# Transposing adj in 32x32 blocks on VectorE, with parametric ReLU scores on ScalarE and half of the alpha products on GpSimd

## What was changed

The transposes of adj leave TensorE. Adj is loaded by four transfers a batch into a layout in which 32x32 block transposes on VectorE give the transposed tile (tensor `at`, in SBUF); they stand between the steps that take hop 1 out of PSUM. To match it, rows are numbered (p t) instead of (t p) in x, out and the tiles of sources. The scores were one VectorE operation on two copies of si (one scaled by 0.2 on ScalarE); now each is one parametric ReLU on ScalarE, from PSUM with sj as its bias, and the exponential follows without a bias. The alpha products of tiles 2 and 3 go to GpSimd. x stays in SBUF in four slots, so its copy for the residual goes; the split transposed x has two slots. The loops over pairs of batches are unrolled, and the warm-up ahead of the first products is 26 products of 512 columns instead of 19 transposes. Wv is loaded on ScalarE's queue; bk and bv are loaded earlier on GpSimd's. Features B have 258 columns instead of 260.

```diff
-WARM_UPS_X = 12
-WARM_UPS_W = 7
+WARM_UPS = 26
...
+    WB = D + 2
+    SJ, SI = D, D + 1
+    Q = 32
+    NQ = P // Q
+    NB = N // Q
     LAST = batch(B - 1)
     EARLY = NT // 2
+    X_SLOTS = 4
+    POOL_ALPHAS = NT // 2
+    DVE_ALPHAS = NT - POOL_ALPHAS
     assert N == 4 * P and D == 2 * P and HOPS == 3 and B % 2 == 0
...
-        adj_ps = psum("adj_ps", [P, 2, 512])
+        si_ps = psum("si_ps", [P, 512])
         xt_ps = psum("xt_ps", [P, 2, 512])
+        warm_ps = psum("warm_ps", [P, 512])
...
-        x_in = sb("x_in", [P, 2, NT, D])
-        x_res = sb("x_res", [P, 2, NT, D])
-        a_in = sb("a_in", [P, 2, NT, N])
-        xt_high = sb("xt_high", [P, DT, N], F32R)
-        xt_low = sb("xt_low", [P, DT, N], F32R)
+        x_in = sb("x_in", [P, X_SLOTS, NT, D])
+        a_blk = sb("a_blk", [P, 2, NB, N // NQ])
+        xt_high = sb("xt_high", [P, 2, DT, N], F32R)
+        xt_low = sb("xt_low", [P, 2, DT, N], F32R)
+        at = sb("at", [P, NT, N])
         xw0 = sb("xw0", [P, 2, NT, WB])
         xw1 = sb("xw1", [P, NT, D])
...
-        x_d = x.rearrange("b (t p) d -> b p t d", p=P)
...
+        a_d = adj.rearrange("b (k r) (q f) -> b q r k f", r=Q, q=NQ)
+        x_d = x.rearrange("b (p t) d -> b p t d", t=NT)
+        out_d = out.rearrange("b (p t) d -> b p t d", t=NT)
+        wk_d = Wk.rearrange("k (t p) e -> k p t e", t=DT)
+        wv_d = Wv.rearrange("(t p) e -> p t e", t=DT)
...
+        def alphas_made(engine, n, j):
+            if j < DVE_ALPHAS:
+                after(engine, dve_alpha_made, DVE_ALPHAS * n.at + j + 1)
+            else:
+                after(engine, pool_alpha_made, POOL_ALPHAS * n.at + j - DVE_ALPHAS + 1)
+        def before_of(n):
+            return Batch(n.at - 1, n.pair, n.slot)
+        def next_to(b, step):
+            return batch(b + step) if 0 <= b + step < B else None
         block = ctx.enter_context(nc.Block())
...
             def load_a(n):
-                sp.dma_start(a_in[:, n.slot], a_d[n.at]).then_inc(a_loaded[n.slot], 16)
-            def replace(n):
-                m = Batch(n.at + 2, n.pair + 1, n.slot)
-                sp.wait_ge(adj_turned, NT * (n.at + 1))
-                load_a(m)
-                sp.wait_ge(xt_turned, DT * (n.at + 1))
-                sp.wait_ge(res_kept, n.at + 1)
-                load_x(m)
+                for q in range(NQ):
+                    sp.dma_start(a_blk[q * Q:(q + 1) * Q, n.slot], a_d[n.at, q]).then_inc(a_loaded[n.slot], 16)
+            def next_a(b):
+                sp.wait_ge(adj_turned, NT * (b.at + 2))
+                load_a(batch(b.at + 3))
+            def next_x(b):
+                sp.wait_ge(y_made, NT * (b.at + 1))
+                load_x(batch(b.at + X_SLOTS))
...
+                    mm = pe.transpose(si_ps[:, t * P:(t + 1) * P],
                                       xw0[:, n.slot, t, SI:SI + 1].to_broadcast([P, P]), ident[:, :])
                 mm.then_inc(si_spread, 1)
-            def turn_adj(n, j):
-                if j == 0:
-                    pe.wait_ge(a_loaded[n.slot], 16 * (n.pair + 1))
-                after(pe, alpha_made[j % 2], 2 * n.at + j // 2)
-                for t in range(NT):
-                    mm = pe.transpose(adj_ps[:, j % 2, t * P:(t + 1) * P],
-                                      a_in[:, n.slot, t, j * P:(j + 1) * P], ident[:, :])
-                mm.then_inc(adj_turned, 1)
...
-            def warm_up(transposes):
-                for _ in range(transposes):
-                    pe.transpose(adj_ps[:, 0, 0:P], ident[:, :], ident[:, :])
+                pe.matmul(warm_ps[:, 0:D], ones[:, :], bk_rows[:, :], start=True, stop=True).then_inc(bias_summed, 1)
+            def warm_up(products):
+                pe.wait_ge(warm_made, 1)
+                for _ in range(products):
+                    pe.matmul(warm_ps[:, :], warm[:, 0:P], warm[:, :], start=True, stop=True)
             def iteration(b, n=None, m=None):
                 hop1(b, 0)
...
                 hop1(b, 2)
                 hop1(b, 3)
                 if n:
-                    for t in range(NT - 1):
+                    for t in range(NT):
                         features_a(n, t)
-                        turn_adj(n, t)
-                    features_a(n, NT - 1)
-                if m:
-                    turn_x(m, 0)
-                    turn_x(m, 1)
-                if n:
-                    turn_adj(n, NT - 1)
-                if b is LAST:
+                        if m and t >= NT - DT:
+                            turn_x(m, t - NT + DT)
+                if b == LAST:
                     for sources in (range(NT // 2), range(NT // 2, NT)):
                         hop2(b, 0, sources)
                         hop2(b, 1, sources)
-                for t in range(2 if b is LAST else 0, NT):
+                for t in range(2 if b == LAST else 0, NT):
                     hop2(b, t)
                     if m:
                         features_b(m, t)
+            warm_up(WARM_UPS)
             pe.wait_ge(ident_made, 1)
-            warm_up(WARM_UPS_X)
             turn_x(FIRST, 0)
             turn_x(FIRST, 1)
             sum_bias()
-            warm_up(WARM_UPS_W)
             pe.wait_ge(w0_split, 1)
             pe.wait_ge(folded_split, 1)
...
-            def slope_si(n):
-                act.wait_ge(si_spread, n.at + 1)
-                act.mul(si_slope[:, :], si_rows(n), SLOPE).then_inc(si_sloped, 1)
+            def leaky(n, j):
+                if j == 0:
+                    act.wait_ge(si_spread, n.at + 1)
+                alphas_made(act, before_of(n), j)
+                act.activation(expo[:, j, :], si_ps[:, :], ACT.Prelu, bias=xw0[:, n.slot, j, SJ:SJ + 1],
+                               alpha=SLOPE).then_inc(leaky_done, 1)
             def exponential(n, j):
-                act.wait_ge(scores_made, NT * n.at + j + 1)
-                act.activation(expo[:, j, :], expo[:, j, :], ACT.Exp,
-                               bias=xw0[:, n.slot, j, SJ:SJ + 1]).then_inc(expo_done, 1)
+                act.wait_ge(leaky_done, NT * n.at + j + 1)
+                act.activation(expo[:, j, :], expo[:, j, :], ACT.Exp).then_inc(expo_done, 1)
             def high_alpha(n, j):
-                act.wait_ge(alpha_made[j % 2], 2 * n.at + j // 2 + 1)
+                alphas_made(act, n, j)
                 act.copy(alpha_high[:, n.slot, j, :], alpha[:, j, :]).then_inc(alpha_high_made, 1)
...
-            def keep_residual(n):
-                act.wait_ge(x_loaded[n.slot], 16 * (n.pair + 1))
-                after(act, y_made, NT * (n.at - 1))
-                act.copy(x_res[:, n.slot], x_in[:, n.slot]).then_inc(res_kept, 1)
             def iteration(b, n=None, m=None, last=None):
                 high_g1(b, 0)
-                if n:
-                    slope_si(n)
                 high_g1(b, 1)
                 if n:
+                    leaky(n, 0)
+                    leaky(n, 1)
                     exponential(n, 0)
                 high_g1(b, 2)
                 if n:
+                    leaky(n, 2)
                     exponential(n, 1)
                 high_g1(b, 3)
                 if n:
+                    leaky(n, 3)
+                    exponential(n, 2)
                     high_g2(n, 0)
-                    exponential(n, 2)
+                    exponential(n, 3)
                     high_g2(n, 1)
-                    exponential(n, 3)
                     high_alpha(n, 0)
                     high_g2(n, 2)
                     high_alpha(n, 1)
...
                     high_x(m, 0)
                     high_x(m, 1)
                 if n:
-                    high_alpha(n, NT - 2)
-                    high_alpha(n, NT - 1)
-                    keep_residual(n)
+                    high_alpha(n, 2)
+                    high_alpha(n, 3)
                 if last:
                     normalise(last)
...
         @block.vector
         def _(dve):
+            def turn_adj(n, j):
+                if j == 0:
+                    dve.wait_ge(a_loaded[n.slot], 16 * NQ * (n.pair + 1))
+                alphas_made(dve, before_of(n), j)
+                dve.transpose(at[:, j, :].rearrange("p (t m) -> p m t", t=NT),
+                              a_blk[:, n.slot, :, j::NT]).then_inc(adj_turned, 1)
             def low_x(m, dt):
                 dve.wait_ge(xt_high_made, DT * m.at + dt + 1)
-                dve.tensor_tensor(xt_low[:, dt, :], xt_ps[:, dt, :], xt_high[:, dt, :].bitcast(F32),
+                dve.tensor_tensor(xt_low[:, m.slot, dt, :], xt_ps[:, dt, :], xt_high[:, m.slot, dt, :].bitcast(F32),
                                   ALU.subtract).then_inc(xt_split, 1)
...
-            def score(n, j):
-                if j == 0:
-                    dve.wait_ge(si_sloped, n.at + 1)
-                    after(dve, alpha_made[0], 2 * n.at)
-                    after(dve, alpha_made[1], 2 * n.at)
-                dve.scalar_tensor_tensor(out=expo[:, j, :], in0=si_slope[:, :],
```

(229 more changed lines are left out.)

39 lines of the change are left out of this document (13 added, 26 removed).

## What the kernel has to compute

```python
Xw = X @ Wv + bv
sj = Xw @ aw[:d, 0]
si = Xw @ aw[d:, 0]
e = jax.nn.leaky_relu(sj[:, None, :] + si[:, :, None] + ab[0], negative_slope=0.2)
alpha_matrix = A * jnp.exp(e)
transition = alpha_matrix / (jnp.sum(alpha_matrix, axis=-1, keepdims=True) + 1e-12)
for k in range(3):
    H = H + Xk @ Wk[k] + bk[k]
    Xk = jnp.einsum('bij,bjd->bid', transition, Xk)
out = _layernorm(X + relu(H), axis=-1)
```

## The kernel as it stood

| | before |
|---|---|
| time, median of 3 runs (lowest to highest) | 392.16 us (391.44 to 392.19) |
| span of the profiled execution | 391.4 us |
| TensorE matmul (PE) busy | 377.2 us, 96% of the span |
| TensorE weight load (PEld) busy | 354.1 us, 90% |
| VectorE (DVE) busy | 298.7 us, 76% |
| ScalarE (ACT) busy | 217.8 us, 56% |
| GpSimd (POOL) busy | 157.9 us, 40% |
| chain of waits that ended last | PE 93%, DVE 4%, DMA 2% |
| transfers | 35.18 MB, 25.9% of the 16 DMA engines' time on the main queue |

### Its profile

How to read it: one execution, slowest core, us unless ns; L and a number is a source line. 1 busy time by engine, 2 the same in 40 slices (tenths; PEclk the granted TensorE clock), 3 DMA queues, 4 the chain that set the end, 5 groups by cost and what they waited for, 6 DMA issues and landing times.

```text
span 391.4 us, 7974 instructions
## 1 busy us (share of the span) xinstructions
PE 377.2 (96%) x2773; PEld 354.1 (90%) x2773; DVE 298.7 (76%) x763; ACT 217.8 (56%) x451; POOL 157.9 (40%) x203
## 2 busy tenths in 40 slices
PE   5799999999999999999999999999999999999993
PEld 4679899999989999998999999899999989999893
DVE  0767787877778778777887877788787778878785
ACT  2264817647384664738467373746737375673832
POOL 2314434445342454534245353424535352453512
PEclk9589999999999999999999999999999999999999
DMA  7604050512406051140604114060411506001013
GB/s 222 247 2 162 2 161 3 180 36 74 144 2 214 0 167 47 64 150 0 214 0 157 57 42 172 0 214 0 148 66 30 184 0 214 0 0 56 1 55 107
DMA packets 26846, 35.18 MB, mean 90 GB/s; under 512 B 1069, under 2 KB 18480, under 8 KB 26832
## 3 DMA queue, kind: packets, MB, share of 16 engines
q1 hardware_dynamic: 26192, 34.34, 25.9%
q10 hardware_dynamic: 560, 0.52, 0.6%
q0 software_dynamic: 80, 0.13, 0.2%
HBM read 26.61 MB, written 8.39 MB: 89 GB/s over the span
## 4 chain that ended last, share of the span: by engine, by line
PE 93%; DVE 4%; DMA 2%; ACT 0%; issue 0%; POOLq 0%; SPq 0%; DVEq 0%; POOL 0%
PE feat_ps L289 12%; PE feat_ps L291 12%; PE feat_ps L290 12%; PE hop_ps L333 8%; PE hop_ps L335 8%; PE hop_ps L334 8%; PE hop_ps L350 7%; PE hop_ps L354 7%; PE hop_ps L351 7%; PE adj_ps L317 7%; PE xt_ps L278 3%; DMA wv_sb<-in_L_gnn_Wv_dram 2%; PE xt_ps L308 2%; DVE scratch L722 1%; DVE dots L740 1%; DVE xt_low L554 0%
## 5 line engine op out<-in xcount | busy, mean ns | idle before, releaser
L791 POOL TENSOR_TENSOR alpha_low<-alpha,alpha_high 128x512 fp32r<-128x512 f32 x63 | 82.2, 1317 | 82.8 <-ACT alpha_high L457 82.8
L289 PE MATMUL feat_ps<-w_high,xt_high 128*128 128x260 f32 (+1 forms) x256 | 92.7, 362 | 3.0 <-DVE w_low L731 1.9
L291 PE MATMUL feat_ps<-w_high,xt_low 128*128 128x260 f32 (+1 forms) x256 | 88.0, 344 | 0.0
L290 PE MATMUL feat_ps<-w_low,xt_high 128*128 128x260 f32 (+1 forms) x256 | 87.8, 343 | 0.0
L463 ACT CAST g_high<-g 128x256 fp32r<-128x256 f32 x64 | 25.9, 405 | 93.5 <-DVE g L603 92.1
L333 PE MATMUL hop_ps<-g_high,alpha_high 128*128 128x258 f32 x256 | 73.9, 289 | 0.0
L335 PE MATMUL hop_ps<-g_high,alpha_low 128*128 128x258 f32 x256 | 72.6, 284 | 0.0
L334 PE MATMUL hop_ps<-g_low,alpha_high 128*128 128x256 f32 x256 | 72.0, 281 | 0.0
L350 PE MATMUL hop_ps<-g_high,alpha_high 128*128 128x256 f32 x248 | 70.5, 284 | 0.0
L354 PE MATMUL hop_ps<-g_low,alpha_high 128*128 128x256 f32 x248 | 69.1, 279 | 0.0
L351 PE MATMUL hop_ps<-g_high,alpha_low 128*128 128x256 f32 x248 | 69.0, 278 | 0.0
(11 more groups left out here) (78 smaller groups left out, 686.9 us busy)
## 6 DMA issues: line engine op xcount, KB each, us to landing
a_in<-in_adj_dram SPq DMA_DIRECT2D x16, 1024.0 KB, 5.3
x_in<-in_x_dram SPq DMA_DIRECT2D x16, 512.0 KB, 3.6
out_dram<-y SPq DMA_DIRECT2D x15, 512.0 KB, 3.1
w_raw<-in_L_gnn_Wk_dram SPq DMA_DIRECT2D x2, 256.0 KB, 8.1
aw_row<-in_L_gnn_aw_dram ACTq DMA_DIRECT2D x1, 256.0 KB, 5.2
w_raw<-in_L_gnn_Wk_dram ACTq DMA_DIRECT2D x1, 256.0 KB, 6.9
wv_sb<-in_L_gnn_Wv_dram SPq DMA_DIRECT2D x1, 256.0 KB, 8.0
out_dram<-y SPq DMA_DIRECT2D x1, 256.0 KB, 2.2
```

The source lines that it names most:

```text
L289: pe.matmul(ps, xh, w_high[:, dt, c0:c1], start=(dt == 0), stop=False)
L290: pe.matmul(ps, xh, w_low[:, dt, c0:c1], start=False, stop=False)
L291: mm = pe.matmul(ps, xl, w_high[:, dt, c0:c1], start=False, stop=(dt == DT - 1))
L791: pool.tensor_tensor(alpha_low[:, n.slot, j, :], alpha[:, j, :], alpha_high[:, n.slot, j, :].bitcast(F32), ALU.subtract).then_inc(alpha_sp ...
```

## Measured

New time over old: 1.024, so slower.

The kernel after takes 400.45 us (median of 4, 400.22 to 401.18), the kernel before in the same runs 391.8 us (390.41 to 392.19): a ratio of 1.024, with an interval of 1.0213 to 1.0267. I had forecast 384 us and a range of 371 to 401 us.

A forecast was written before the change was run, and what follows sets the result against it. TensorE was taken to bind in the steady state: 1.76 us a batch of transposes go, 1.2 us return as waits, leaving 0.55 us a batch, 8 us over 15; forecast 384 us, range 371 to 401 us.

The forecast's parts named there:

- What TensorE is freed of: TensorE, transposes of adj: four groups a batch at 0.44 us each, about 1.76 us a batch.
- The waits that come in: TensorE: features A of tile 2 waits about 1 us, features B some 0.4 us; 1.2 us expected back.
- The way to the other side: Strongest case for slower (0.29): a parametric ReLU or block transpose costs 0.6 us more, TensorE waits in full; about 420 us.
- ScalarE's load: ScalarE after the spread of si: slope (0.50 us) goes, four parametric ReLUs of about 0.63 us come; about 9.9 us queued.
- The head: Start of the kernel, ahead of the steady state: taken as unchanged, within 2 us.
- GpSimd and the loads: GpSimd has room for two more products; loads of adj in short pieces are asked for two batches ahead.

## Looking back

### Why the prediction was wrong

**The main cause.** Taking the transposes of adj from TensorE freed 1.76 us a batch, but the order of the work that was left turned more than that into waits, 2.3 us: 1.65 us at the third tile of features A, which needs its bank of PSUM back, and 0.64 us around features B, which need the next x split. The period of a batch went from 22.93 to 23.58 us and the time from 391.8 to 400.45 us. The proof is the order alone: with nothing left out and three moves in the lists (the high parts of features A ahead of score operations on ScalarE, the transposes of the next x one tile earlier, its split ahead of the last tile's), the kernel took 371.79 us, with a period of 21.46 us and 0.26 us of these waits left. In the order of the change, two things made the wait of the third tile long, in about equal parts: block transposes over dense rows (0.70 us instead of 1.155 us each, adj then in another order of elements) took 0.69 us off the period, the high part of features A's first tile ahead of two more score operations on ScalarE took 0.79 us off, and both together 1.41 us (381.92 us).

**What TensorE is freed of** was right. The prediction took four groups of 0.44 us, 1.76 us a batch; the run with the three moves got 1.47 us of it, 22.93 less 21.46, with 0.26 us still waited at the third tile.

**The waits that come in** were named rightly and sized wrongly, and this is the step that failed. The prediction saw that high_g2 of tile 0 (ScalarE's step that takes the high part of the first tile of features A) stands behind seven score operations, that tile 2 of features A then waits for its bank and that features B wait for x, and it put 1.2 us a batch on both. They cost 2.3 us. Two terms make up the difference:

- The block transpose was taken at the length of a product of its size, 0.68 us. It took 1.155 us. The prediction asked only whether VectorE stays below TensorE over a whole batch, and it does (19.05 of 24.00 us); but its step per tile of hop 1 exceeds TensorE's (1.82 against 1.45 us), so g comes late and ScalarE's first score operation starts 1.87 us after the spread of si. With the same transposes over dense rows, 0.70 us each, the period was 22.89 us and the time 391.86 us: 0.69 us a batch hang on this.
- Of the rest, tile 2 lost about 1 us in that run, as estimated. Features B lost 0.64 us, not 0.4 us: 0.4 us before they could start, and 0.24 us more within their first six matmuls. The prediction had also rounded its own two waits of 1 and 0.4 us down to 1.2 us.

The run with dense rows shows the rest of the error: 22.89 us a batch is no gain over the 22.93 us of before, so even with the transposes as short as assumed, the forecast of 384 us was too low.

**The way to the other side** was that a transpose takes 0.6 us longer than a plain operation, and that TensorE waits for all of it, 420 us. The first half nearly came true (0.475 us more). The second did not: of the 1.9 us that four transposes took more, TensorE waited for 0.69 us, since VectorE still had idle time to take up the rest (busy for 19.05 of 24.00 us).

**ScalarE's load** was about right: the parametric ReLU takes 0.59 us to the next start and the exponential 0.52 us, and ScalarE's busy time is unchanged (217.6 us, 217.8 us before). There is one table load, at the start, so the two functions do not reload tables against each other. The kernel before with only the scores changed to the parametric ReLU, in the same place of the list, and its loops unrolled took 394.83 us, 0.8% slower: little beside the loss here.

**The head** was not unchanged but 2.3 us shorter up to the spread of si in the first iteration; just beyond the 2 us that I allowed, and to the faster side.

**GpSimd and the loads** do not bind: with both as in the change, the three moves left TensorE only 0.26 us of wait a batch.

### What to carry to other kernels

Work that is taken from the engine that binds may have been the distance between two uses of a buffer. Before counting its time as gained, list for each bank what frees it, and move those steps to the front of the other engines' lists; here one such move was worth 0.79 us a batch and all of them 2.1 us, against 1.76 us for the transposes themselves. And a step put between the hand-offs of a pipelined stage should fit, with the hand-off, into the time that the binding engine takes for a tile, or what waits behind it must have slack: here the long transposes cost 0.69 us a batch in the one order and at most some 0.3 us in the other.

### What the runs showed of the hardware that I had not expected

- A block transpose of 128x512 float32 took 0.70 us over dense rows of 32 and 1.155 us when it read every fourth element and wrote 128 elements apart. The Trainium skill's page "SBUF — State Buffer", section "Door 1: The DMA port swizzle", says that consecutive accesses are at full rate within a 16-byte line, and that each crossing to a new line costs; a stride of four float32 crosses at every element. The slower time agrees with that rule; since both strides were changed at once, no run here shows that the source's is the one. The section also gives four fp32 as how far one can stride for free; whether that takes in a stride of exactly four, no run here settles.
- The residual step of VectorE, which reads two tensors in SBUF, takes 0.42 us alone and 0.8 to 1.5 us while GpSimd works on alpha. In the trace of the kernel with three moves:

```profile
199.34 0.48 DVE L571 SCALAR_TENSOR_TENSOR h<-hop_ps,inv_sum,xw 128x256 f32<-128x256 f32 x1
199.85 1.48 DVE L581 SCALAR_TENSOR_TENSOR y<-h,x_in 128x256 f32<-128x256 f32 x1
```

```profile
198.32 1.48 POOL L719 TENSOR_TENSOR alpha<-at,expo 128x512 f32<-128x512 f32 x1
199.76 1.29 POOL L724 TENSOR_TENSOR alpha_low<-alpha,alpha_high 128x512 fp32r<-128x512 f32 x1
```

  The step before it, which reads PSUM and SBUF, keeps its 0.48 us. The long ones do not run slower evenly: this one ends at 201.33, 0.28 us after the subtraction on GpSimd that had started before it (199.76 to 201.05), and the one of 0.80 us in the kernel after ends 0.29 us after such a subtraction too, as if each had waited for it. The Trainium skill's page "GPSIMD Engine Reference", section "Specifications", says that GpSimd's way to SBUF is shared with VectorE and contended by VectorE's instructions with two SBUF inputs, and the trace agrees. It was off TensorE's path here.
- A wait of TensorE cost more than its idle time. Behind the wait of tile 2 the first matmul of 512 columns took 0.34 us to the next start instead of 0.23 us. The first six matmuls of features B took 0.97 us behind their wait, against 0.73 us before; about 0.07 us of that is a second short wait inside them, for the low part of the second half of x. The loss is not of waits alone: behind a group of transposes, with no wait, such a matmul took 0.32 us.
